# TensorE's order within a slot pair: both row products first, then both chunks of sums

## The diff under test

TensorE's loop takes the slots in pairs (an even unit's slot and the odd unit's slot after it). It issues both rows of the pair and only then what belonged to each of the two slots: warm-up products, due chunks, turning of sums. Nothing else is edited; the lists of the other engines stay as they were.

```diff
-            for u, m in ORDER:
-                row(u, m)
-                if (u, m) == (0, 0):
-                    turn_quarter(NQ - 1)
-                if slot(u, m) < PART_AT[1] and todo[0][0] > slot(u, m):
-                    keep_warm(WARM)
-                while todo and todo[0][0] <= slot(u, m):
-                    chunk(*todo.pop(0)[1:])
...
+            for _, both in itertools.groupby(ORDER, key=lambda um: slot(*um) // 2):
+                both = list(both)
+                for u, m in both:
+                    row(u, m)
+                    if (u, m) == (0, 0):
+                        turn_quarter(NQ - 1)
+                for u, m in both:
+                    if slot(u, m) < PART_AT[1] and todo[0][0] > slot(u, m):
+                        keep_warm(WARM)
+                    while todo and todo[0][0] <= slot(u, m):
+                        chunk(*todo.pop(0)[1:])
...
```

More of the change, by code:

```diff
@@ L1 @@
+import itertools
 import concourse.bass as bass
@@ L1236, in _ @@
             todo = list(CHUNKS)
-            for u, m in ORDER:
-                row(u, m)
-                if (u, m) == (0, 0):
-                    turn_quarter(NQ - 1)
-                if slot(u, m) < PART_AT[1] and todo[0][0] > slot(u, m):
-                    keep_warm(WARM)
-                while todo and todo[0][0] <= slot(u, m):
-                    chunk(*todo.pop(0)[1:])
-                ib, rest_slot = divmod(slot(u, m), 8 * UB)
-                if ib and rest_slot in TURNS:
-                    turn_sums(ib - 1, TURNS.index(rest_slot))
+            for _, both in itertools.groupby(ORDER, key=lambda um: slot(*um) // 2):
[9 more added lines that the diff above has]
+                        chunk(*todo.pop(0)[1:])
+                    ib, rest_slot = divmod(slot(u, m), 8 * UB)
+                    if ib and rest_slot in TURNS:
+                        turn_sums(ib - 1, TURNS.index(rest_slot))
             while todo:
```

## What the kernel has to compute

```python
# h = relu(layernorm(x)); then for all 8 heads, N = 8192 nodes, D = 32
h = (h @ W.T).reshape(n, H, D)
attn = s_src[:, None, :] + s_dst[None, :, :] + adj[:, :, None] * We[:, 0] + be
attn = jnp.where((adj > 0)[:, :, None], attn, -jnp.inf)
attn = softmax(leaky_relu(attn, 0.2), axis=1)
out = x + einsum('ijh,jhd->ihd', attn, h).reshape(n, H * D) + x_normed @ Wr.T + br
```

## Where the time went without the edit

| | before |
|---|---|
| time, median of 3 (range) | 849.08 us (847.7 to 849.89) |
| span of the profiled execution | 845.9 us (cores 838.7 to 846.0) |
| TensorE busy | 791.2 us, 94% |
| VectorE busy | 736.3 us, 87% |
| ScalarE busy | 716.7 us, 85% |
| GpSimd busy | 634.7 us, 75% |
| share of TensorE in the chain that ended last | 76% |
| mean granted TensorE clock, the two dies | 0.968, 0.974 of full |

### Its profile

The page is one execution under the profiler, slowest core; times in us unless marked ns, Lnnn a source line. Parts: engine busy times, 40 slices in busy tenths (PEclk is TensorE's granted clock), DMA queues, the critical chain, the costliest instruction groups (busy, mean ns, idle before and its releaser), DMA issues.

```text
span 845.9 us, 14328 instructions; the slowest of 8 cores (838.7 to 846.0 us)
## 1 busy us (share of the span) xinstructions
PE 791.2 (94%) x5629; PEld 200.2 (24%) x5633; DVE 736.3 (87%) x954; ACT 716.7 (85%) x866; POOL 634.7 (75%) x224
## 2 busy tenths in 40 slices
PE   5884887999999999999999998999999999999995
PEld 3662663211111111111111111111111111111111
DVE  5787898789999999999999988899999999999982
ACT  3573775689999999999999997899999999999982
POOL 3135683798888888888888888688888888888701
PEclk7997899899999999999999998899999999999998
DMA  6999588322222222222222223222222222222000
GB/s 200 291 213 220 171 211 180 109 77 77 78 77 78 77 78 77 77 78 78 77 77 78 78 78 105 86 78 77 77 78 78 77 77 77 78 79 79 27 1 29
DMA packets 76106, 83.45 MB, mean 99 GB/s; under 512 B 14208, under 2 KB 59264, under 8 KB 76032
## 3 DMA queue, kind: packets, MB, share of 16 engines
q1 hardware_dynamic: 76032, 82.47, 33.6%
HBM read 62.37 MB, written 20.09 MB: 97 GB/s over the span
## 4 chain that ended last, share of the span: by engine, by line
PE 76%; DVE 8%; DMA 7%; issue 3%; POOL 3%; ACT 2%; SPq 1%; DVEq 0%; ACTq 0%; POOLq 0%
PE num L1210 29%; PE den_bank L1213 28%; PE v L1192 18%; DMA ps<-in_x_dram 2%; DMA plain_dram<-tbl 2%; DVE logits L820 2%; DMA raw<-in_adj_dram 1%; DMA table_dram<-stage 1%; DVE ps L980 1%; DVE ps L749 1%; DVE g_log L837 1%; POOL pen L500 1%; DVE q_mid L883 1%; POOL tbl L514 1%; POOL tbl L517 1%
## 5 line engine op out<-in xcount | busy, mean ns | idle before, releaser
L980 DVE SCALAR_TENSOR_TENSOR ps<-v,tbl 128x1024 f32<-128x1024 f32 (+1 forms) x583 | 618.0, 1091 | 64.4 <-POOL tbl L517 28.3
L689 ACT ACTIVATE ps<-ps,shift 128x1024 f32<-128x1024 f32 x512 | 571.8, 1145 | 56.4 <-DVE ps L980 40.6
L1210 PE MATMUL num<-ps,table 128*32 128x512 f32 x2048 | 274.4, 609 | 0.5 <-ACT ps L689 0.3
L1213 PE MATMUL den_bank<-ps,table 128*2 128x512 f32 x2048 | 267.1, 595 | 0.0
L1192 PE MATMUL v<-drow,sel 27*128 27x512 bf16 x1024 | 202.5, 388 | 7.5 <-DVE ps L980 4.5
L500 POOL TENSOR_SCALAR pen<-raw 128x2048 f32<-128x2048 f32 x32 | 171.7, 5365 | 8.1 <-POOL tbl L517 4.5
L1192 PEld LDWEIGHTS v<-drow,sel 27*128 27x128 bf16 x1024 | 48.9, 91 | 442.9 <-DVE ps L980 230.9
L514 POOL TENSOR_TENSOR tbl<-pen,raw 128x2048 f32<-128x2048 f32 x32 | 146.7, 4585 | 2.5
L517 POOL TENSOR_TENSOR tbl<-tbl,pen 128x2048 f32<-128x2048 f32 x32 | 146.6, 4583 | 0.0
L511 POOL TENSOR_SCALAR tbl<-raw 128x2048 f32<-128x2048 f32 x32 | 60.9, 1902 | 72.3 <-DVE ps L980 71.9
L1139 PE MATMUL v<-ps 128*128 128x272 f32 x256 | 77.4, 429 | 19.3 <-ACT ps L624 15.9
(11 more groups left out here) (124 smaller groups left out, 207.2 us busy)
## 6 DMA issues: line engine op xcount, KB each, us to landing
raw<-in_adj_dram SPq DMA_DIRECT2D x32, 1024.0 KB, 5.6
table<-table_dram SPq DMA_DIRECT2D x64, 268.0 KB
table_dram<-stage SPq DMA_DIRECT2D x16, 536.0 KB, 5.8
plain_dram<-tbl SPq DMA_DIRECT2D x16, 512.0 KB, 5.9
ps<-in_x_dram SPq DMA_DIRECT2D x3, 2048.0 KB, 21.0
sel<-col_dram SPq DMA_DIRECT2D x128, 6.0 KB
ps<-in_x_dram SPq DMA_DIRECT2D x1, 1024.0 KB, 13.2
resid_dram<-pen SPq DMA_DIRECT2D x1, 1024.0 KB, 13.4
```

What stands on the lines that cost most here:

```text
L689: nc.scalar.activation(two, two, ACT.Exp, bias=shift[:, m:m + 1], scale=scales[m]).then_inc(p_ready, 1)
L980: ins = v.scalar_tensor_tensor(ps[:, u % PS_RING, m, lo:hi, :].rearrange("p t i -> p (t i)"), V[u % 2][:, cols], 0.0, tbl[:, u // 2 % 2, u ...
L1210: ins = mm(NUM[part][g * D:(g + 1) * D, :], table[:, s, j, m * D:(m + 1) * D], ps[:, u % PS_RING, m, j, :], start=False, stop=False, skip_ ...
L1213: ins = mm(DEN[g * D:g * D + 2, :], table[:, s, j, C + 3 * g + part:C + 3 * g + part + 2], ps[:, u % PS_RING, m, j, :], start=False, stop= ...
```

## A guess before measuring

TensorE, never idle, was taken as the bound. Eight pairs of 2.54 us plus stalls of 1.1 and 0.1, less 0.1, against 20.7 us, lose 0.7 us in 30 groups, 21 us; likeliest 865 us, range 843 to 880.

## Timing with the edit

The kernel now needs 0.56% more time.

| | before | after |
|---|---|---|
| time, median of 9 runs | 848.89 us | 853.37 us |
| ratio (95% interval) | | 1.0056 (1.0043 to 1.0070) |
| span of the profiled execution | 845.9 us | 852.7 us |
| steady group of eight slot pairs | 20.85 us | 21.09 us |
| TensorE busy | 791.2 us, 94% | 773.9 us, 91% |

The changed kernel is 0.56% slower. Some executions run about 2% longer, with a lower granted clock on one die or both, and the times and medians of this text are those of the others. The main stage repeats every 16 slots, because the odd and the even buffer are each refilled once and GpSimd makes one set of tables in that time. I call this a group; its length is the distance from one first refill copy, or one L511/L513 of GpSimd, to the corresponding one of the next group. Lines shift by two in the changed file: L1192 is now L1194, L980 is L982, L683 is L685, L511 is L513.

What follows compares the result with a forecast made beforehand.

Steps and rivals of the forecast that it cites:

- TensorE as the limit of the kernel before: Main stage before the change: TensorE is never idle, 116 slots in 150 us, 1.29 us a slot.
- What an ordinary pair takes: Main stage, new order: an ordinary pair settles near 2.54 us, against 2.59 us before.
- TensorE's own work: Each pair in the new order: two rows of 0.32 us and chunks of 1.85 us, 2.49 us instead of 2.59.
- The odd row's wait until VectorE has scored both buffers in turn: VectorE's second score ends at 2.85 us; the next pair's odd row, wanted at 2.8, is only just in time.
- The refill stall: Once in eight pairs the odd row waits 1.1 us for ScalarE's refill, and the two chunks queued behind wait too.
- 0.1 us regained: In each group of eight pairs, the pair after the stall regains 0.1 us.
- the even unit's refill: In each group of eight pairs, ScalarE's refill for the even unit adds about 0.1 us.
- the difference of the two group lengths: Eight pairs: 21.5 us less 0.1 in the new order, against 20.7 us before; 0.7 us lost a group.
- The factor of 30: The 512 slots hold 32 groups of eight pairs, some 30 of them in steady state.
- The way to the other side: ScalarE's refill comes early, the odd row hardly waits, saved transitions stay: 837 us; chance of faster 0.18.

## Afterwards

### Why the prediction was right in direction and wrong in size

**Main cause.** Every 16 slots (a group of eight slot pairs) the odd unit's score buffer is refilled by ScalarE. With both rows first, the odd unit's row waits once a group for that refill, and both chunks stand behind it in TensorE's queue. That pair takes 3.45 us against 2.52 us for the others, 0.93 us lost a group, while the saved changes between rows and chunks bring 0.7 us. The group grew from 20.85 to 21.09 us, and 26 steady groups make 6.1 us of it. With the new order in that pair alone, the group took 21.69 us and the kernel 872.5 us instead of 847.3.

**A second limit lies right behind the first.** With the new order everywhere but in that pair, the stall was gone, yet the group still took 21.03 us and the kernel 849.2 us against 847.3 for the kernel before. So the stall sets the measured length, but without it 0.18 of the 0.23 us a group, and 1.9 of the 4.5 us in the time, are still there, from GpSimd: the tables it makes for VectorE form a loop with the scores, 11.1 us on GpSimd and 9.9 us until VectorE has read the odd unit's last score. Halving GpSimd's last table operation shows it. With the stall left in, the group stayed at 21.09 us; with the stall gone as well, it fell to 20.43 us and the kernel took 829.5 us. The kernel before with the same short tables kept its 20.85 us, but took 837.3 and 839.3 us, since the short tables also save about 10 us in the unsteady parts. The fair gain of the order without its stall is therefore about 9 us, or 0.42 us a group.

**TensorE as the limit of the kernel before: right.** It was said to have no idle time in the main stage. Halving GpSimd's last table operation left the steady group at 20.85 us; the start and the block boundary of the stage did get shorter, so the statement holds for the steady groups alone.

**What an ordinary pair takes: right by luck, and its saving too small.** The prediction put the pair at 2.54 us and measured are 2.52 us, but it was added up from two terms that are both off and cancel. TensorE's own work was put at 2.49 us, with a row behind a row at 0.32 us; that row takes 0.22 us and the work 2.39 us. The odd row's wait until VectorE has scored both buffers in turn was put at 0.05 us and comes to 0.13 us, more than half of the possible gain. The pair saves 0.09 us (2.61 to 2.52), where 0.05 us (2.59 to 2.54) were forecast.

**The refill stall: right in mechanism, a little too large.** It was told as 1.1 us for the odd unit, 0.1 us for the even one, 0.1 us regained; the even unit's refill brought no wait and the odd one 0.93 us.

**The step that failed is the last, the difference of the two group lengths: "21.5 us, less 0.1 ... against 16 x 1.29 = 20.7 us ... 30 x 0.7 = 21 us".** Two nearly equal sums are taken from each other, and the measured difference is 0.23 us, not 0.7. Three small errors, all on the same side, make the missing 0.47: the stall terms 0.17 us too large, the ordinary pairs 8 x 0.02 = 0.16, and the old group too short by 0.15. The last is an error of reading and rounding: 1156 matmul records at ten a slot are 115.6 slots in 150 us, 20.76 us for sixteen, and some of these records only touch the stretch; rounding to 116 slots and 1.29 us took off another 0.12 us, of which the sum put 0.06 us back (16 x 1.29 is 20.64). Numerator slots of 1.32 us and denominator slots of 1.29 us, read from start to start, give 8 x 1.316 + 8 x 1.29 = 20.85 us. Errors of about 2% of either sum were two thirds of the difference, so the direction was hardly safer than the size. The factor of 30 was too large as well: 26 groups are steady, and the block boundary grew shorter by 2.3 us instead of longer.

**The way to the other side, 837 us if the refill came early: it did not happen, and GpSimd is why.** The refill was made to come early in one kernel and was hidden behind a chunk in another; both took 849 us, at a group of 21.03 us. The prediction never looked at GpSimd. In the old order VectorE waited 0.87 us a group for a table without TensorE ever standing still; in the new one, with the refill pair left in the old order, VectorE waits 0.93 us for it, and TensorE then stands 0.74 us at the odd row with two chunks queued. That the old order caught up because its rows came one at a time is my reading, and no run tests it.

### What to carry to other kernels

An engine that runs its list in order makes everything behind a wait pay for it, so grouping work of one kind to save change-over time is worth the saving less every wait that used to be hidden by the work now queued behind it; find the group's one member with the longest feed (here a refill by another engine) and leave it ungrouped. Before promising the gain, list every loop of the stage with its length in the new order, not just the busiest engine: here the refill's took 21.09 us and GpSimd's 21.03 us, and taking one away only uncovered the other; the next, 20.43 us, appeared when both were gone. Where the forecast is a difference of such sums, read the periods from start to start of a recurring instruction and not from counts in a window.

### What the runs showed of the hardware

Two products that use TensorE's array in different shapes, and here also in different types, cost about 0.1 us extra at each change: a chunk before a row took 0.98 to 1.00 us, a chunk directly behind one of its kind 0.86 us (four in 3.43 us at the end of the kernel before, 828.48 to 831.91), and a row behind a row that had nothing to wait for 0.22 us instead of 0.32.

```profile
828.48 3.62 PE L1213 MATMUL den_bank<-ps,table 128*2 128x512 f32 x32
831.91 1.90 PE L1210 MATMUL num<-ps,table 128*32 128x512 f32 x16
```

The steady period of a loop over five engines was far more exact than the total time: 20.853 to 20.856 us on all eight cores of the kernel before, where the timed total spread by 4 us over nine runs. What varied was the start of the main stage, 57.3 to 61.4 us between cores for the same work, and the block boundary, 70.1 to 72.6 us.
